# Delta rule by chunks: block inverse in place over four turns, masks and key scaling on GpSimd, decay sums for four chunks at once

**Trace summary.** How to read it: one execution, slowest core, us unless ns; L and a number is a source line. 1 busy time by engine, 2 the same in 40 slices (tenths; PEclk the granted TensorE clock), 3 DMA queues, 4 the chain that set the end, 5 groups by cost and what they waited for, 6 DMA issues and landing times. The chain is left out here.

```text
span 6958.2 us, 144861 instructions
## 1 busy us (share of the span) xinstructions
PE 5325.8 (77%) x46453; PEld 3551.8 (51%) x46453; DVE 3787.3 (54%) x8115; ACT 2474.1 (36%) x5792; POOL 2037.3 (29%) x1912
## 2 busy tenths in 40 slices
PE   6688900055999999920498999999899999899787
PEld 5344400011444444410277777777777777777433
DVE  5355502644555555540266566666566566656688
ACT  1111100011333333300355555555555555555322
POOL 4100065722444444436311111111111111111344
PEclk6899955588999999965688998998899898998899
DMA  1233353666444444410244444444444444444687
GB/s 31 87 92 95 93 138 87 157 190 199 132 130 133 132 132 133 125 32 1 54 109 114 114 109 108 121 115 108 115 116 113 113 113 109 117 118 108 176 237 220
DMA packets 950749, 822.57 MB, mean 118 GB/s; under 512 B 675511, under 2 KB 676284, under 8 KB 950027
## 3 DMA queue, kind: packets, MB, share of 16 engines
q1 hardware_dynamic: 804807, 532.76, 28.0%
q0 software_dynamic: 133024, 261.57, 13.8%
q10 hardware_dynamic: 12320, 20.49, 0.8%
HBM read 477.17 MB, written 336.53 MB: 117 GB/s over the span
## 5 line engine op out<-in xcount | busy, mean ns | idle before, releaser
L1255 PE MATMUL tokens_p_w<-tokens_w,tokens_xT 128*125 128x512 f32 x2560 | 1133.1, 595 | 0.0
L1621 POOL DMA_INDIRECT delta_xv<-values,delta_idx_l x162 | 158.3, 977 | 2025.6 <-DVE delta_s L1668 2025.0
L1255 PEld LDWEIGHTS tokens_p_w<-tokens_w,tokens_xT 128*125 128x125 f32 x2560 | 468.6, 188 | 542.8 <-issue 542.8
L1745 ACT ACTIVATE delta_gb<-all_at_or_after,delta_xe 128x128 f32<-128x128 f32 x1360 | 415.9, 392 | 324.4 <-DMA delta_xe<-keys,delta_idx_e 324.4
L1844 PE MATMUL delta_e<-all_ident,delta_xe 128*128 128x128 f32 x676 | 130.4, 324 | 504.2 <-DMA delta_xe<-keys,delta_idx_e 308.9
L1759 ACT ACTIVATE delta_dec<-delta_e,delta_xe 128x128 f32<-128x128 f32 x1352 | 385.1, 368 | 270.7 <-PE delta_e L1852 270.7
L1656 DVE TENSOR_TENSOR delta_lane_x<-delta_lane_x,delta_lane_p 128x30 f32<-128x30 f32 (+2 forms) x1230 | 408.6, 332 | 42.9
L1698 DVE TENSOR_TENSOR delta_bm<-delta_e,delta_dec 128x512 f32<-128x512 f32 x338 | 216.4, 682 | 388.4 <-PE delta_e L1857 379.7
L1652 DVE TENSOR_TENSOR delta_lane_p<-delta_lane_a,delta_lane_x 128x30 f32<-128x30 f32 (+2 forms) x1230 | 405.6, 330 | 34.8
L1851 PE MATMUL delta_e<-delta_gb,all_before 128*128 128x512 f32 x676 | 424.0, 714 | 0.2 <-ACT delta_gb L1745 0.2
L1935 PE MATMUL delta_c<-delta_r,delta_U 128*128 128x64 f32 x2560 | 351.8, 296 | 30.7 <-DVE delta_r L1667 30.7
(11 more groups left out here) (353 smaller groups left out, 11401.7 us busy)
## 6 DMA issues: line engine op xcount, KB each, us to landing
o<-delta_o SPq DMA_DIRECT2D x160, 256.0 KB, 2.4
values<-tokens_row SPq DMA_DIRECT2D x80, 448.0 KB
within<-delta_bm SPq DMA_DIRECT2D x672, 32.0 KB, 1.6
delta_lane_a<-within SPq DMA_DIRECT2D x42, 512.0 KB
inv<-delta_lane_x SPq DMA_DIRECT2D x41, 512.0 KB, 2.6
invT<-delta_lane_t SPq DMA_DIRECT2D x41, 512.0 KB, 3.5
delta_U<-invT SPq DMA_DIRECT2D x648, 32.0 KB
agg<-edges_blank SPq DMA_DIRECT2D x1, 18711.0 KB
```

The costliest lines, as they stand in the source:

```text
L1255: last = nc.tensor.matmul(p_w[j][b][0:TP, :], xT[:, b, c], w[:, j, c], start=c == 0, stop=c == KC - 1)
L1745: last = nc.scalar.activation(gb[:, 4 * n + q], k["at_or_after"][:], ACT.Copy, scale=xe[:, b, col:col + 1])
```

**Timings so far.**

- time, median of three runs: 6970.03 us (6932.8 to 6979.95)
- profiled execution, its own time: 6959.92 us
- its span: 6958.2 us
- mean granted clock of TensorE: 0.866
- TensorE busy: 5325.8 us, 77%
- VectorE busy: 3787.3 us, 54%
- ScalarE busy: 2474.1 us, 36%
- GpSimd busy: 2037.3 us, 29%

**Computes.**

```python
def step(S, x):
    qt, kt, vt, bt, gt = x
    S = S * jnp.exp(gt)[..., None, None]
    kv = jnp.einsum('bhk,ebhkv->ebhv', kt, S)
    delta = (vt[None] - kv) * bt[..., None]
    S = S + kt[None, :, :, :, None] * delta[..., None, :]
    ot = jnp.einsum('bhk,ebhkv->ebhv', qt * scale, S)
    return (S, ot)
```

**Patch.** The lane block is masked once by GpSimd and then eliminated in place, with its rows dealt over four turns rather than two; it has the other sign, which three copies on ScalarE take account of. The -30000 products go; GpSimd instead sets the query products to zero above the diagonal, and it scales the keys, which VectorE did. The sums of the decays are made by two products for four chunks, where three products were made for each; the third sum is read from the last column of the decay matrix. Where the lanes are stored, transposed and loaded changes with it. The diff, without counters and some declarations:

```diff
-        lane_a = m.sb("lane_a", [P, TR, TR])
-        lane_x = m.sb("lane_x", [P, TR, TR])
+        lane = m.sb("lane", [P, 2, TR, TR])
...
-                    if w.begun(ahead - 4):
-                        sp.wait_ge(*VX.after(group(w, ahead - 4), f"x{ROWS[-1]}"))
+                    if w.begun(ahead - 8):
+                        sp.wait_ge(inv_out, g.of(32, -32))
...
-                    sp.dma_start(lane_a[:].rearrange("p j i -> p (j i)"), d["within"][odd].rearrange("c h b j i -> (c h b) (j i)")).then_inc(lanes_in, 16)
+                    sp.dma_start(lane[:, odd].rearrange("p j i -> p (j i)"), d["within"][odd].rearrange("c h b j i -> (c h b) (j i)")).then_inc(lanes_in, 16)
...
                 def store_lanes(w, ahead):
...
-                    sp.dma_start(d["inv"][odd].rearrange("c h b i j -> (c h b) (i j)"), lane_x[:].rearrange("p i j -> p (i j)")).then_inc(inv_out, 16)
+                    sp.dma_start(d["invT"][odd].rearrange("c h b j i -> (c h b) (j i)"), lane[:, odd].rearrange("p j i -> p (j i)")).then_inc(inv_out, 16)
...
-                    sp.dma_start(d["invT"][odd].rearrange("c h b j i -> (c h b) (j i)"), lane_t[:].rearrange("p j i -> p (j i)")).then_inc(inv_out, 16)
+                    sp.dma_start(d["inv"][odd].rearrange("c h b i j -> (c h b) (i j)"), lane_t[:].rearrange("p i j -> p (i j)")).then_inc(inv_out, 16)
...
                 def turn(w):
...
-                    if w.t % 4 == 2 and w.begun(2):
-                        store_lanes(w, 2)
...
+                    if w.t % 4 == 2 and w.begun(2):
+                        store_lanes(w, 2)
...
+                    pool.wait_ge(*GL.after(w.at(L - 2), "kd"))
...
+                def shown(w):
+                    p, b = w.at(M), w.buf(M, 2)
+                    pool.wait_ge(*VL.after(p, "pm1"))
...
+                    nc.gpsimd.affine_select(out=pm[:, b], in_=pm[:, b], pattern=[[0, H], [1, P]], compare_op=ALU.is_ge, fill=0.0, base=0, channel_multiplier=-1).then_inc(*GL.done("pm"))
...
+                def scaled_keys(w):
+                    p, b = w.at(M), w.buf(M, 2)
+                    pool.wait_ge(*VL.after(p, "exk"))
+                    pool.wait_ge(*xl_in.after(w.at(M, 2), b))
+                    pool.wait_ge(*TC.after(w.at(M - 2), "s"))
...
+                    nc.gpsimd.tensor_tensor(heads(kd[:, b]), heads(xk[:, b, 0:DIM]), over_c(exk[:, b]), ALU.mult).then_inc(*GL.done("kd"))
...
+                def masked_lanes(w, ahead):
+                    g, odd = group(w, ahead), (w.t + ahead) // 4 % 2
+                    pool.wait_ge(lanes_in, g.of(16, 16))
...
+                    nc.gpsimd.affine_select(out=lane[:, odd], in_=lane[:, odd], pattern=[[-1, TR], [1, TR]], compare_op=ALU.is_ge, fill=0.0, base=0, channel_multiplier=0).then_inc(*GX.done("masked"))
...
                 def turn(w):
+                    if w.begun(M):
+                        shown(w)
...
+                    if w.begun(M):
+                        scaled_keys(w)
+                    if w.t % 4 == 3 and w.begun(5):
+                        masked_lanes(w, 5)
...
             @block.vector
             def _(dve):
-                def lanes(w, ahead, rows, first=False):
-                    g = group(w, ahead)
-                    if first:
-                        dve.wait_ge(*SX.after(g, "init"))
-                        diagonal = lane_x[:].rearrange("p i j -> p (i j)")[:, 0:TR * TR:TR + 1]
-                        nc.vector.memset(diagonal, 1.0).then_inc(*VX.done("diag"))
+                def lanes(w, ahead, rows):
+                    g, odd = group(w, ahead), (w.t + ahead) // 4 % 2
+                    y = lane[:, odd]
+                    if rows[0] == ROWS[0]:
+                        dve.wait_ge(*GX.after(g, "masked"))
+                        nc.vector.memset(y.rearrange("p j i -> p (j i)")[:, 0:TR * TR:TR + 1], -1.0).then_inc(*VX.done("diag"))
...
-                        part = lane_p[:, 0:n * j].rearrange("p (i c) -> p i c", c=j)
+                        part = lane_p[:, 0:n * j].rearrange("p (c i) -> p c i", i=n)
...
-                        nc.vector.tensor_tensor(part, lane_a[:, j, j + 1:TR].unsqueeze(2).to_broadcast([P, n, j]),
-                                                lane_x[:, j, 0:j].unsqueeze(1).to_broadcast([P, n, j]), ALU.mult).then_inc(*VX.done(f"p{j}"))
+                        nc.vector.tensor_tensor(part, y[:, j, j + 1:TR].unsqueeze(1).to_broadcast([P, j, n]),
+                                                y[:, 0:j, j].unsqueeze(2).to_broadcast([P, j, n]), ALU.mult).then_inc(*VX.done(f"p{j}"))
...
-                        below = lane_x[:, j + 1:TR, 0:j]
-                        nc.vector.tensor_tensor(below, below, part, ALU.subtract).then_inc(*VX.done(f"x{j}"))
+                        beyond = y[:, 0:j, j + 1:TR]
+                        nc.vector.tensor_tensor(beyond, beyond, part, ALU.subtract).then_inc(*VX.done(f"x{j}"))
...
                 def rows(w):
...
-                    grown = ex[:, b, 0:H].rearrange("p (n q) -> p n q", n=2).unsqueeze(3).to_broadcast([P, 2, 4, C])
+                    grown = ex[:, w.t // 4 % 4, 0, w.buf(0, 4)].rearrange("p (n q) -> p n q", n=2).unsqueeze(3).to_broadcast([P, 2, 4, C])
...
+                    dve.wait_ge(*VS.after(group(w, 0), "gselB"))
...
-                    nc.vector.tensor_tensor(s1[:], state[:], over_c(gsel[:, b]), ALU.mult).then_inc(*VC.done("s1"))
+                    nc.vector.tensor_tensor(s1[:], state[:], over_c(gsel[:, w.t // 4 % 4, w.buf(0, 4)]), ALU.mult).then_inc(*VC.done("s1"))
...
                 def scales(w):
...
-                    dve.wait_ge(*SL.after(p, "ex"))
+                    dve.wait_ge(*SE.after(p, "dec1"))
+                    dve.wait_ge(*GL.after(w.at(L - 2), "kd"))
...
-                    nc.vector.scalar_tensor_tensor(exk[:, b].rearrange("p (q n) -> p n q", n=2), ex[:, b, H:2 * H].rearrange("p (n q) -> p n q", n=2), on,
-                                                   xk[:, b, KEY_B:KEY_LB].rearrange("p (q n) -> p n q", n=2), ALU.mult, ALU.mult).then_inc(*VL.done("exk"))
+                    nc.vector.tensor_scalar(exk[:, b].rearrange("p (q n) -> p n q", n=2), dec[:, w.buf(L, NB), :, P - 1].rearrange("p (n q) -> p n q", n=2), on, None, ALU.mult).then_inc(*VL.done("exk"))
...
+                def fades(w, ahead):
+                    g, r4 = group(w, ahead), (w.t + ahead) // 4 % 4
+                    dve.wait_ge(*SS.after(g, "ex"))
+                    on = keep["goes_on"][:, bass.ds(w.at(ahead + 1).of(1, 0), 4)]
...
-                        nc.vector.tensor_scalar(gsel[halves[n], b], ex[halves[n], b, 2 * H + 4 * n:2 * H + 4 * n + 4], on[halves[n]], None, ALU.mult).then_inc(*VL.done(name))
-                    dve.wait_ge(*VL.after(p, "exk"))
-                    nc.vector.tensor_tensor(heads(kd[:, b]), heads(xk[:, b, 0:DIM]), over_c(exk[:, b]), ALU.mult).then_inc(*VL.done("kd"))
+                        nc.vector.tensor_tensor(gsel[halves[n], r4], ex[halves[n], r4, 1, :, 4 * n:4 * n + 4], over_c(on[halves[n]], 4), ALU.mult).then_inc(*VS.done(name))
...
                 def turn(w):
...
-                    share = {0: (range(1, 5), range(5, 9), range(9, 13), 4), 1: (range(13, 18), range(18, 23), range(23, TR - 1), 3)}.get(phase)
-                    if share and not w.begun(share[3]):
-                        share = None
+                    ahead = {3: 5, 0: 4, 1: 3, 2: 2}[phase]
+                    share = {3: ((), range(1, 7)),
+                             0: (range(7, 12), range(12, 15)),
+                             1: (range(15, 20), range(20, 24)),
+                             2: (range(24, TR - 1), ())}[phase] if w.begun(ahead) else ((),) * 2
...
-                    if share:
-                        lanes(w, share[3], share[0])
+                    if share[0]:
+                        lanes(w, ahead, share[0])
...
-                    if share:
-                        lanes(w, share[3], share[1])
...
-                    if share:
-                        lanes(w, share[3], share[2])
...
-                    if phase == 3 and w.begun(5):
-                        lanes(w, 5, (), True)
+                    if share[1]:
+                        lanes(w, ahead, share[1])
...
+                    if phase == 2 and w.begun(6):
+                        fades(w, 6)
...
+                    act.wait_ge(*TS.after(group(w, E - 8), "sums"))
+                    nc.scalar.copy(gs[:, (w.t + E) // 4 % 2, w.buf(E, 4)].rearrange("p (n q) -> p n q", n=2), xe[:, w.buf(E, 2), KEY_G:KEY_W].rearrange("p (q n) -> p n q", n=2)).then_inc(*SE.done("g"))
...
-                def lanes_init(w, ahead):
-                    g = group(w, ahead)
-                    act.wait_ge(lanes_in, g.of(16, 16))
+                def lanes_turned(w, ahead):
+                    g, odd = group(w, ahead), (w.t + ahead) // 4 % 2
+                    act.wait_ge(*VX.after(g, f"x{ROWS[-1]}"))
...
```

(124 more changed lines are left out.)

5 lines of the change are left out of this document (1 added, 4 removed).

**After the run.** Run time went up by 3.7%.

The changed kernel takes 7228.85 us (7184.26 to 7292.06), the kernel before 6956.91 us beside it: a ratio of 1.037, with a 95% interval of 1.0293 to 1.0447. It is slower, where a gain of 260 us was forecast.

A forecast was written before the change was run, and what follows sets the result against it. TensorE was taken to bound turns without lane work; four turns at 15.0 us plus 4 us waiting and 5 us slow spell give 69 us, 17.25 each. Over 160 turns, 1.65 us less each saves 260 us: 6710 us, between 6470 and 6910.

The forecast's parts named there:

- About 1.7 us less of TensorE's work in each turn, 16.7 to 15.0 us: Delta rule, TensorE: removed mask products (0.85 us) and most decay sums (up to 1.2 us) shorten each undisturbed turn.
- The waits for the key products mostly go: TensorE's waits for masked key products, 26.1 us per 500 us, mostly vanish: VectorE loses key scaling, lane rows span four turns.
- 1 to 2 us for the mask and 1 us for the keys: GpSimd, ahead of the late gathers: estimated times of the query-product mask and key scaling, from 1.9 us per 1024-element product.
- the 4 us of the lane mask: GpSimd, one turn in four: 4 us of new waiting, as the lane mask first waits for a load.
- the sum of four turns: Delta rule: 4 x 15.0 + 4 + 5 = 69 us for four turns, 17.25 us each.
- half a slow spell: Behind the lane mask's wait: 5 us per four turns, half the 10 us by which a slow turn (26.8 us) exceeds 16.7.
- The way to slower that was named: Late gathers 3 us late every turn, slow spells stay: 82 us for four turns, 7230 us in all; slower: 0.08.

**Why the prediction was wrong.**

The forecast was 6710 us; the kernel before took 6957 us and the changed kernel 7229 us.

The main cause of the loss is the order of GpSimd's turn: the change put three new operations of GpSimd ahead of the late gathers, which bring the queries of the same turn. With all gathers put first and nothing else altered, the kernel took 6767 us, 462 us less, and a gain of 2.8% over before. The 462 us have two halves of nearly the same size:

- The lane mask, in one turn of four, waits for the load of its block, and costs idle time. In one such turn GpSimd stood 7.0 us, the late gathers came after it, and TensorE idled 8.5 us for the transposes of the queries; that turn takes 26.5 us on average, against 18.8 before. With the lane mask alone put behind the late gathers the kernel took 7004 us, 225 us less, and over the same 148 of the 160 turns TensorE's idle time fell from 411 to 203 us, its granted clock staying at 0.80 to 0.81.
- The key scaling stops VectorE, and that costs clock. In 51 of 160 turns it meets VectorE's right-hand side r, made of two tiles in SBUF, which releases the solve and the late gathers: r went from 0.68 us to 1.06 us on average, and to 1.95 us in one of these turns. In 64 others the smaller product behind r took 1.55 us in place of 0.42. With the key scaling back on VectorE the kernel took 6998 us, 231 us less. A mask on a spare tile in its place, which stretches r to 1.30 us on average in the stretch read, brought it to 7255 us; a fill that takes nearly the same time in GpSimd's queue but leaves r at 0.68 us, only to 7061 us. So about 194 of the 257 us come by the stop and some 60 us by the queue. Between mask and fill TensorE's idle time differs by 43 us over 148 turns and its busy time by 164 us, with a granted clock of 0.80 beside the mask and 0.85 beside the fill. The order with all gathers first avoids this half too: the late gathers wait for r, so what stands behind them cannot meet it, and GpSimd stops VectorE in lane rows, where TensorE's waits that follow from it come to some 50 us from 3,600 to 6,400 us.

Point by point:

- "About 1.7 us less of TensorE's work in each turn, 16.7 to 15.0 us" was nearly right: turns at the full clock have a median of 15.5 us after the change and 16.9 us before, 1.4 us less. But only 31 of 148 turns had the full clock.
- "The waits for the key products mostly go" was right: TensorE's waits for them, 161 us from 3,600 to 6,400 us before, are not among its waits after the change.
- "1 to 2 us for the mask and 1 us for the keys" was right as durations, 1.09 and 1.05 us, but they did not enter the sum at all: the only wait in it is the 4 us of the lane mask. That GpSimd's work would stop VectorE stood nowhere.
- The step that failed is the sum of four turns, 15.0 us for each, 4 us for the lane mask's wait and 5 us for half a slow spell, 69 us; it measured 82.1. It took three turns as undisturbed, with nothing for GpSimd's work against VectorE, and TensorE's clock as full in them. The new wait and half of a slow spell, 9 us, would put the fourth turn at 24 us; it takes 26.5. The other three were taken at 15.0 us and take 19.6, 18.5 and 17.5 us: 10.6 of the 13.1 us that are missing. The slow clock was halved in the sum; the granted clock of those turns fell instead, from 0.90 to 0.80. With all gathers first it is 0.88, and four turns sum to 71.7 us (16.7, 16.6, 18.8, 19.6), near the 69 us of the sum.
- The way to slower that was named, late gathers in every turn and 82 us for four turns, has the right engine and, by chance, the right sum; it was given a chance of 0.08. Its path was not quite the one found: most of the lateness of the ordinary turns came through VectorE, not through GpSimd's queue.

The Trainium skill, GPSIMD Engine Reference, section 1 (Specifications), says that GpSimd's SBUF interfaces are shared with VectorE, with contention against VectorE's instructions that have two SBUF inputs. The traces agree on the two inputs: r, which reads two tiles in SBUF, was stretched to 1.95 us beside the key scaling, while the first step of r (r1), which reads PSUM and SBUF, kept 0.69 us beside GpSimd's mask.

How much of the loss is idle time and how much the clock can be estimated from the 148 turns, which took 242 us longer. TensorE's idle time grew by 176 us (235 to 411). Its busy time is 2,623 us at a clock of 0.80; if busy time goes as one over the clock, that is some 2,330 us at the 0.90 of the kernel before, whose busy time was 2,557 us. So the lower clock cost about 290 us, and the removed products gave back about 225, or 1.5 us a turn.

What stays open is how the stop of VectorE lowers the clock. r itself lost 61 us over the whole delta rule, and TensorE's named waits for r are 47 us, from 3,600 to 6,400 us, while the stop is worth some 194 us. Which of the stretched products carries the cost was not separated. In the three kernels in which r is stretched the clock over these turns is 0.80 or 0.81; in the seven others, the kernel before among them, it is 0.83 to 0.90. This goes together, but the step between was not shown.

**What to carry to other kernels.**

When work moves to an engine that mostly waits, look at what it issues after that work: an engine that also issues gathers should issue them first, above all ahead of anything that waits for a load (225 us here). An operation of GpSimd has to be priced on VectorE too, at the place in time where it will run: 1.05 us of scaling that saved VectorE 0.69 us made another product of VectorE, on the chain, up to 1.6 us longer. Where it cannot be avoided, it belongs beside work of VectorE that less depends on. The gain that the removed products promised was there all along, and came out when the order was changed (0.9719).

**What the runs showed of the hardware.**

- A VectorE product of two tiles in SBUF, 0.68 us alone, waits for an elementwise operation of GpSimd that reads SBUF: up to 2.26 us beside the key scaling, and 2.30 us beside a mask that reads a single tile. GpSimd does not wait: its key scaling took 1.05 to 1.06 us in every turn, also where VectorE's product had started up to 0.65 us ahead of it. A fill by GpSimd of 0.97 or 1.82 us, which reads nothing, left VectorE's product at 0.68 us.
- TensorE's clock can stay low behind a wait, without further idle time. In the kernel before, the masked key products kept TensorE waiting for 3.83 us, and in the turn that came next it shows no idle time at all, yet took 26.63 us at a mean granted clock of 0.53, near the lower of its two levels (1.2 of 2.4 GHz):

```profile
4720.35:4746.98 26.63, 26.63 (x242) 22.38 (x241) 7.19 (x16) 9.44 (x27) 2.83 (x3) 0.53 0.39 109
```

- The clock does not follow the idle time alone: over 148 turns it was 0.80 with 411 us idle in the changed kernel, 0.81 with 203 us with the lane mask put last, and 0.85 with 400 us with the key scaling back on VectorE.
